# Gates turned and spread over the whole array in the last stage of a graph network on one core

## The chip, the cores and the metric

The kernel runs on one core of one Trainium2 chip. The metric is the device time of one execution in microseconds; lower is better.

## What is computed

Four layers with residuals over 6250 nodes of 256 features and 100000 edges: a mean-aggregating graph layer, a mixture of eight experts, a graph attention layer, and a last mixture of four small experts beside a shared network. The change lies in the last layer alone. Cut to it, for each node (x is the layer's input, before which the attention sums are divided out):

```python
h = _layernorm(x)
gates = softmax(h @ gW + gb)                       # 4 experts
topv, topi = top_k(gates, 2)
topw = softmax(topv)
shared = relu(relu(h @ sW1 + sb1) @ sW2 + sb2) @ sW3 + sb3
expert = relu(relu(h @ eW1[e] + eb1[e]) @ eW2[e] + eb2[e]) @ eW3[e] + eb3[e]
out = x + shared + sum(topw[k] * expert[topi[k]] for k in (0, 1))
```

## The kernel before, in words

The nodes are held in 49 tiles of 128. The last stage (from L2054) handles them in groups of 3, 4 and then six times 7 tiles (`TG`), in rounds. A round `r` runs three things beside each other, step by step: it finishes group `r` (VectorE divides the attention sums, adds the residual and takes the moments: `scale`, `add`, `moments`, `variance`, `normal`), it turns and gates group `r-1` (`turn`, `gate` on TensorE, two tiles a step, then the chain `gates_a`, `gates_b`, `gates_c` on VectorE with two exponentials on ScalarE), and it runs the networks of group `r-2`, one tile a step. The order on each engine is written out by hand; engines wait for each other by semaphores.

TensorE's work for a tile `t` in a step, in this order:

- `turn_gates` (L2240 to L2244): waits for the group's gates, then turns them. `GP[:, t, :]` holds for 128 nodes 39 columns of bf16: for each of four experts three bf16 parts of its gate, each three times (36 columns, `GK`), and three columns of ones (`KB` = 39). It is the stationary operand, a bf16 identity the moving one, so the result `pGT` has 39 rows.
- `second_layers`: the shared layer (L2229) and the expert layer (L2236). The latter writes 64 of the 128 rows at a time, two experts to a pair.
- `spread_gates` (L2251): two matmuls with the stationary `pick` (39 rows, ones where a row belongs to the expert) and the moving `GT`, the bf16 copy of `pGT` that ScalarE makes (L2316). They give each expert's gate on the 64 rows of that expert (`pGB`). VectorE multiplies the second layer's output `E2` with it (`gated`, L2490).
- `first_layers` of tile `t+1` (L2215 shared, L2220 experts).
- `third_layers` (L2259 to L2264): the bias pass with the stationary `GT` (39 rows) and the moving `BT` (the parts of the biases), then the shared layer (L2261) and the expert pairs (L2264).

With a group to be turned, `turn` (L2198) stands ahead of `turn_gates` and ahead of `first_layers`, and `gate` (L2205) ahead of `spread_gates` and of `third_layers`. Each f32 matmul shows as two records in the trace, each bf16 one as one.

On ScalarE, a step of tile `t` is the copy of `pGT` (L2316), the second layer's relus (L2318, L2321), in one step of a round the root (L207) and the exponential of the gates (L2329), each with a table load, and then the first layer's relus of tile `t+1` (L2310). VectorE builds `pick`, `BT` and the ones of `GP` in `tables` (L2370 to L2394) in round 1.

Of the kernel before, what the change touches and what calls it, by code (L numbers as in the profile page):

```python
# [11 lines left out]
P = 128  # L12
ALU = mybir.AluOpType
# [4 lines left out]
BF16 = mybir.dt.bfloat16  # L18
# [5 lines left out]
UNROLL = 7  # L24
# [63 lines left out]
def build(nc, z, a, out):  # L88
    N, D, NT, KD, Q, NS, R = z.N, z.D, z.NT, z.KD, z.Q, z.NS, z.R
# [35 lines left out]
    def make(ctx):  # L125
        def sb(name, shape, dt=F32):
            return ctx.enter_context(nc.sbuf_tensor(name, shape, dt))

        def ps(name, shape, dt=F32):
            return ctx.enter_context(nc.psum_tensor(name, shape, dt))  # L130

        def sem(name):
            one = ctx.enter_context(nc.semaphore(name))
            spent.append(one.num)
            return one

        return sb, ps, sem

    with top:
        sb, _, sem = make(top)  # L140

        s_gath_l0 = [sem(f"s_gath_l0_{k}") for k in range(R)]
# [91 lines left out]
        with edge:  # L234
            sb, ps, sem = make(edge)
# [64 lines left out]
            with ExitStack() as ctx:  # L300
                sb, ps, sem = make(ctx)
# [126 lines left out]
            with ExitStack() as ctx:  # L428
                sb, ps, sem = make(ctx)
# [219 lines left out]
        with ExitStack() as ctx:  # L649
            sb, ps, sem = make(ctx)  # L650
# [547 lines left out]
        with route:  # L1198
            sb, ps, sem = make(route)
# [8 lines left out]
            with ExitStack() as ctx4:  # L1208
                sb, ps, sem = make(ctx4)
# [81 lines left out]
            sb, ps, sem = make(route)  # L1291
# [7 lines left out]
            with ExitStack() as ctx:  # L1299
                sb, ps, sem = make(ctx)  # L1300
# [220 lines left out]
            with ExitStack() as ctx:  # L1521
                sb, ps, sem = make(ctx)
# [169 lines left out]
        with late:  # L1692
# [8 lines left out]
            with ExitStack() as ctx:  # L1701
                sb, ps, sem = make(ctx)
# [347 lines left out]
            H1, H2, HS = a["eb1"].shape[0], a["eb2"].shape[0], a["sb1"].shape[1]  # L2050
            sb, ps, sem = make(late)
# [7 lines left out]
            PAIRS = FE // 2  # L2059
# [6 lines left out]
            with ExitStack() as ctx:  # L2066
                sb, ps, sem = make(ctx)
                TG = (3, 4) + (UNROLL,) * ((NT - 7) // UNROLL)
                NTG = len(TG)
                TF = [sum(TG[:g]) for g in range(NTG + 1)]  # L2070
# [19 lines left out]
                E2g = sb("E2g", [P, PAIRS, P])  # L2090
                GK = 9 * FE
                KB = GK + 3
                GP = sb("GP", [P, NT, KB], BF16)
                GT = sb("GT", [KB, 2, P], BF16)
                rest = sb("rest11", [P, 2, UNROLL, FE])
                ident_b = sb("ident_b", [P, P], BF16)
                pick = sb("pick", [KB, PAIRS, 2, H2], BF16)
                braw = sb("braw", [KB, 3, D])
                bpart = sb("bpart", [KB, 3, D], BF16)
                BT = sb("BT", [KB, D], BF16)  # L2100
                dig = sb("dig", [KB, 3])
                who = sb("who", [KB, FE])
                eb2p = sb("eb2p", [P, PAIRS])
# [4 lines left out]
                pE2 = ps("pE211", [P, 512])[:, 0:PAIRS * P].rearrange("p (q n) -> p q n", n=P)  # L2108
                pG = ps("pG11", [P, 512])
                pGB = pG[:, 0:PAIRS * P].rearrange("p (q n) -> p q n", n=P)  # L2110
                pGT = pG[0:KB, PAIRS * P:(PAIRS + 1) * P]
                pSo = [ps(f"pSo11{i}", [P, 512]) for i in range(2)]
                s_w = sem("s_w10")
                s_const = sem("s_const10")
# [15 lines left out]
                s_gp = sem("s_gp11")  # L2130
                s_gt = sem("s_gt11")
# [25 lines left out]
                with nc.Block() as block:  # L2157
# [32 lines left out]
                    def _(pe):  # L2190
# [47 lines left out]
                                mm.then_inc(s_l2, 1)  # L2238

                        def turn_gates(t):  # L2240
                            pe.wait_ge(s_gp, [t < e for e in TF[1:]].index(True) + 1)
                            if t:
                                pe.wait_ge(s_gts, t)
                            nc.tensor.matmul(pGT, GP[:, t, :], ident_b[:], start=True, stop=True).then_inc(s_gt, 1)  # L2244

                        def spread_gates(t):
                            pe.wait_ge(s_gts, t + 1)
# [2 lines left out]
                            for q in range(PAIRS):  # L2250
                                mm = nc.tensor.matmul(pGB[:, q, :], pick[:, q].rearrange("k h n -> k (h n)"), GT[:, t % 2, :],  # L2251
                                                      start=True, stop=True)
                            mm.then_inc(s_gb, 1)

                        def third_layers(t):
                            if t >= 2:
                                pe.wait_ge(s_add, t - 1)
                            o_ = pSo[t % 2][:, 0:D]
                            nc.tensor.matmul(o_, GT[:, t % 2, :], BT[:], start=True, stop=False)  # L2259
                            pe.wait_ge(s_r2, t * N2 + 1)  # L2260
# [36 lines left out]
                    def _(act):  # L2297
# [14 lines left out]
                        def second_layers(t):  # L2312
                            act.wait_ge(s_gt, t + 1)
                            if t:
                                act.wait_ge(s_l3, t)
                            nc.scalar.activation(GT[:, t % 2, :], pGT, ACT.Copy).then_inc(s_gts, 1)  # L2316
                            act.wait_ge(s_l2, t * N2 + 1)
# [46 lines left out]
                    @block.vector  # L2364
                    def _(dve):
                        loc = Local(dve, s_dve)
                        dve.wait_ge(s_const, 1)
                        dve.wait_ge(s_w, 32)

                        def tables():  # L2370
                            dve.wait_ge(s_w11, 16 * NLOAD)
                            loc.tick(nc.vector.memset(GP[:, :, GK:KB], 1.0))
                            loc.tick(nc.vector.tensor_copy(ident_b[:], ident[:]))
                            for half in range(2):
                                rows = slice(half * H2, (half + 1) * H2)
                                loc.tick(nc.vector.tensor_copy(eb2p[rows], eb2[rows, half:FE:2]))
                            for j in range(3):
                                loc.tick(nc.vector.tensor_reduce(dig[:, j:j + 1], ident[0:KB, j:KB:3], AX_X, ALU.add))
                            for e in range(FE):
                                loc.tick(nc.vector.tensor_reduce(who[:, e:e + 1], ident[0:KB, 9 * e:9 * e + 9:3], AX_X,  # L2380
                                                                 ALU.add))
                            for j in range(3):
                                loc.link(nc.vector.tensor_copy(bpart[:, j], braw[:, j]))
                                if j < 2:
                                    loc.link(nc.vector.tensor_tensor(braw[:, j + 1], braw[:, j], bpart[:, j], ALU.subtract))
                            for q in range(PAIRS):
                                for half in range(2):
                                    e = 2 * q + half
                                    loc.tick(nc.vector.tensor_copy(pick[:, q, half], who[:, e:e + 1].to_broadcast([KB, H2])))
                            loc.link(nc.vector.tensor_scalar(BT[:], bpart[:, 0], dig[:, 0:1], None, ALU.mult))  # L2390
                            for j in (1, 2):
                                loc.link(nc.vector.scalar_tensor_tensor(out=BT[:], in0=bpart[:, j], scalar=dig[:, j:j + 1],
                                                                        in1=BT[:], op0=ALU.mult, op1=ALU.add))
                            dve.sem_inc(s_set, 1)  # L2394

                        def scale(t, g):
# [67 lines left out]
                        def gates_c(g):  # L2464
                            n = TG[g]
                            wide = lambda v: v.unsqueeze(2).to_broadcast([P, n, FE])
                            p0, p1, got = pr[:, 0, 0:n], pr[:, 1, 0:n], G4[:, TF[g]:TF[g + 1]]
                            dve.wait_ge(s_ed2, g + 1)
                            loc.link(nc.vector.tensor_scalar(p0, p1, 1.0, None, ALU.add))
                            loc.link(nc.vector.reciprocal(p0, p0))  # L2470
                            loc.link(nc.vector.tensor_tensor(p1, p1, p0, ALU.mult))
                            loc.tick(nc.vector.tensor_tensor(got, sel[:, 0, 0:n], wide(p0), ALU.mult))
                            loc.link(nc.vector.tensor_tensor(eq[:, 0:n], sel[:, 1, 0:n], wide(p1), ALU.mult))
                            loc.link(nc.vector.tensor_tensor(got, got, eq[:, 0:n], ALU.add))
                            left = got
                            for i in range(3):
                                thirds = GP[:, TF[g]:TF[g + 1], 0:GK].rearrange("p t (e i j) -> p t e i j", i=3, j=3)[
                                    :, :, :, i]
                                loc.link(nc.vector.tensor_copy(thirds, left.unsqueeze(3).to_broadcast([P, n, FE, 3])))
                                if i < 2:  # L2480
                                    loc.link(nc.vector.tensor_tensor(rest[:, i, 0:n], left, thirds[:, :, :, 0], ALU.subtract))
                                    left = rest[:, i, 0:n]
                            dve.sem_inc(s_gp, 1)
# [12 lines left out]
                        for r in range(NTG + 2):  # L2496
# [3 lines left out]
                            if r == 1:  # L2500
                                tables()
# [27 lines left out]
                            if tg and sg + 2 >= steps:  # L2529
                                gates_c(r - 1)  # L2530
# [44 lines left out]
```

## Time and profile before

| what | us |
|---|---|
| median of 3 runs | 3503.57 |
| lowest and highest run | 3503.41, 3505.68 |
| the profiled execution, its own time | 3500.79 |
| its span, first to last instruction | 3499.0 |
| TensorE matmul busy in the span | 2759.6 |
| VectorE, ScalarE busy | 1661.3, 1174.6 |

The last stage takes the span from some 3109 us on. Times in the rows are counted from the span's start. A shape such as `39*128` is rows by columns of the part of the array that the record uses, as the stationary operand gives it. A matmul's end is modelled, so records overlap in the timeline; their starts are what is read.

### The profile page before, as it was taken

What the parts mean: (1) busy time and instruction counts of PE and PEld (TensorE: products, weight loads), DVE (VectorE), ACT (ScalarE), POOL (GpSimd) and SP (SyncE); (2) the same over time, 40 slices, a digit from 0 to 9 for tenths busy, and PEclk for the clock granted to TensorE, in tenths of its full rate; (3) what the DMA queues carried; (4) which work ended last, traced back from release to release, by engine and by line L of the source; (5) the groups of instructions that cost most, each with busy time, mean ns of one, the idle gap of its engine ahead of it and who ended that gap; (6) DMA issues with size and microseconds to landing.
All of it is one profiled execution on the core that took longest, in us unless ns stands there. A gap on an engine that the chain in (4) does not pass through costs nothing. (4 is left out here: it accounts for less than half of the span.)

```text
span 3499.0 us, 54559 instructions
## 1 busy us (share of the span) xinstructions
PE 2759.6 (79%) x12865; PEld 2243.3 (64%) x12866; DVE 1661.3 (47%) x4450; ACT 1174.6 (34%) x4242; POOL 1718.7 (49%) x1812
## 2 busy tenths in 40 slices
PE   1777888888876799999999536777777776768999
PEld 1556666666664688888888424555555554547887
DVE  5233445454457211111111646777777777765441
ACT  4010000000011122222222345556556556534554
POOL 2777777777770222222222047777777777600000
PEclk8898889898887899999999777888888887878999
DMA  6333333333331222222211544444444444300000
GB/s 211 105 107 115 109 110 110 110 111 109 110 110 28 85 85 86 89 83 91 86 62 60 166 126 111 109 110 109 111 109 110 110 110 111 95 18 15 21 21 22
DMA packets 157913, 328.20 MB, mean 94 GB/s; under 512 B 40279, under 2 KB 95640, under 8 KB 153608
## 3 DMA queue, kind: packets, MB, share of 16 engines
q0 software_dynamic: 85824, 236.38, 23.9%
q1 hardware_dynamic: 56444, 76.49, 6.5%
q10 hardware_dynamic: 15468, 13.35, 1.2%
q8 instruction: 66, 1.08, 0.1%
q14 instruction: 111, 0.91, 0.1%
HBM read 286.32 MB, written 41.86 MB: 94 GB/s over the span
## 5 line engine op out<-in xcount | busy, mean ns | idle before, releaser
L611 POOL DMA_INDIRECT G<-g_rows,srcT x784 | 741.9, 946 | 370.0 <-issue 229.7
L611 POOL DMA_INDIRECT G<-h_rows,srcT x784 | 753.1, 961 | 238.7 <-issue 237.2
L1798 PE MATMUL pS<-G,O 128*128 x2336 | 655.5, 448 | 37.6 <-issue 28.9
L804 PE MATMUL pS<-G,O 128*128 x2336 | 566.3, 406 | 118.8 <-SPq L791 66.0
L1798 PEld LDWEIGHTS pS<-G,O 128*128 128x128 f32 x2336 | 509.2, 220 | 184.8 <-issue 59.3
L804 PEld LDWEIGHTS pS<-G,O 128*128 128x128 f32 x2336 | 473.9, 205 | 207.7 <-issue 130.4
L1867 ACT ACTIVATE G<-G 128x32 f32<-128x32 f32 x2352 | 503.2, 307 | 0.0
L1465 ACT ACTIVATE HE<-pH,b1s 128x256 f32<-128x256 f32 x432 | 204.5, 473 | 584.9 <-PE pH L1427 584.9
L1427 PE MATMUL pH<-XT,w1s 128*128 128x256 f32 x1728 | 384.9, 382 | 1.2 <-SPq L1398 1.2
L1437 PE MATMUL pY<-w2s,HE 128*128 128x256 f32 x1728 | 381.9, 380 | 0.0
L1356 POOL DMA_INDIRECT y_rows<-YE,yidx x108 | 109.3, 1012 | 528.4 <-DVE YE L1492 511.9
L1427 PEld LDWEIGHTS pH<-XT,w1s 128*128 128x128 f32 x1728 | 330.9, 192 | 46.5 <-issue 1.6
L1437 PEld LDWEIGHTS pY<-w2s,HE 128*128 128x128 f32 x1728 | 324.6, 190 | 41.3
L913 ACT ACTIVATE HT<-pT 128x512 f32<-128x512 f32 x49 | 29.2, 596 | 809.1 <-PE pT L818 808.9
L1808 PE MATMUL pA<-ident,SCO 128*64 128x128 f32 x196 | 52.1, 422 | 285.2 <-ACT SCO L1849 285.2
L1956 DVE SCALAR_TENSOR_TENSOR O<-iota_bank,tile_base,dstT 128x1024 f32<-128x1024 f32 x146 | 187.4, 1284 | 170.7 <-PE pS L1798 126.5
L624 DVE SCALAR_TENSOR_TENSOR O<-iota_bank,tile_base,dstT 128x1024 f32<-128x1024 f32 x149 | 191.2, 1283 | 134.3 <-issue 133.3
L1808 PEld LDWEIGHTS pA<-ident,SCO 128*64 128x64 f32 x196 | 26.3, 159 | 295.8 <-ACT SCO L1849 292.3
L1051 DVE TENSOR_TENSOR ACC<-ACC,pS 128x257 f32 x146 | 61.9, 424 | 319.0 <-PE pS L804 319.0
L1480 DVE COPY XT<-pX 128x512 f32<-128x512 f32 x55 | 38.0, 691 | 346.1 <-PE pX L1413 346.1
L1492 DVE TENSOR_TENSOR YE<-pY,b2s 128x256 f32<-128x256 f32 x108 | 40.8, 419 | 317.5 <-PE pY L1437 317.5
L2036 DVE TENSOR_TENSOR G<-G,pM 128x2560 f32<-128x2560 f32 x49 | 138.3, 2823 | 35.3 <-ACT pM L1861 33.0
(328 smaller groups left out, 3188.0 us busy)
## 6 DMA issues: line engine op xcount, KB each, us to landing
w1s<-in_W_dram SPq DMA_DIRECT2D x16, 1024.0 KB, 5.0
w2s<-in_W_dram SPq DMA_DIRECT2D x16, 1024.0 KB, 7.7
G<-h_rows,srcT POOLq DMA_INDIRECT x784, 2.8
Y<-y_rows SPq DMA_DIRECT2D x49, 256.0 KB, 4.5
G<-g_rows,srcT POOLq DMA_INDIRECT x784
g_rows<-OUT SPq DMA_DIRECT2D x49, 132.0 KB, 2.3
h_rows<-ACC SPq DMA_DIRECT2D x7, 896.0 KB, 4.1
out_dram<-X SPq DMA_DIRECT2D x48, 128.0 KB
```

The source lines that it names most:

```text
L611: pool.indirect_dma_start(out=G[:, c % (ring * Q), 0:width], out_offset=None, in_=rows, in_offset=bass.IndirectOffsetOnAxis(ap=srcT[:, c:c ...
L624: return nc.vector.scalar_tensor_tensor(out=O[:, k], in0=iota_p[:].unsqueeze(1).to_broadcast([P, Q, P]), scalar=base, in1=dstT[:, bass.ds( ...
L804: mm = nc.tensor.matmul(pS[k][:, 0:W], O[:, k, q, :], G[:, bass.ds((s % R0) * Q + q, 1), :].rearrange("p a d -> p (a d)"), start=(q == 0), ...
L1356: pool.indirect_dma_start(out=y2_rows, in_=YE[:, k, h, :], in_offset=None, out_offset=bass.IndirectOffsetOnAxis(ap=yidx[:, k, h:h + 1], ax ...
L1427: mm = nc.tensor.matmul(pH[b % 3][:, 0:z.TOK], w1s[:, k, m, b * P:(b + 1) * P], XT[:, k, m, :], start=(m == 0), stop=(m == KD - 1))
L1437: mm = nc.tensor.matmul(pY[h][:, 0:D], HE[:, b, h * P:(h + 1) * P], w2s[:, k, b, :], start=(b == 0), stop=(b == KH - 1))
L1465: nc.scalar.activation(HE[:, b, :], pH[b % 3][:, 0:z.TOK], ACT.Relu, bias=b1s[:, k, b:b + 1]).then_inc(s_relu, 1)
L1798: mm = nc.tensor.matmul(pS[:, bass.ds((w % BANKS) * BANK, NR)], O[:, k, q, :], G[:, bass.ds((s % R) * Q + q, 1), 0:NR].rearrange("p a d -> ...
L1808: tr = nc.tensor.transpose(pA[0:64, j * P:(j + 1) * P], SCO[:, k % 2, j].rearrange("p f r -> p (f r)"), ident[:])
L1867: loc.tick(nc.scalar.activation(part[:, 0:HC], part[:, 0:HC], ACT.Copy, scale=part[:, HC:HW]))
L1956: nc.vector.scalar_tensor_tensor(out=O[:, k], in0=iota_p.unsqueeze(1).to_broadcast([P, Q, P]), scalar=tile_base[:, bass.ds(w0 + k + 2, 1)] ...
L2036: loc.tick(nc.vector.tensor_tensor(c[:, :, :, 0:HC], c[:, :, :, 0:HC], w.unsqueeze(3).to_broadcast([P, BC - SHARE, HEADS, HC]), ALU.mult))
```

## The change

`GP`, `pick`, `GT` and `BT` get all 128 rows or columns. What lies outside the 39 in use is zero, cleared once on VectorE at the head of the block. `GP` no longer keeps all 49 tiles but two groups of up to 7, so `gates_c` waits, from the third group on, until the group before last has been turned. `pGT` and the copy `GT` have 128 rows. The columns of every matmul, their number and their order stay.

```diff
-                GP = sb("GP", [P, NT, KB], BF16)
-                GT = sb("GT", [KB, 2, P], BF16)
+                GP = sb("GP", [P, 2, UNROLL, P], BF16)
+                GT = sb("GT", [P, 2, P], BF16)
...
-                pick = sb("pick", [KB, PAIRS, 2, H2], BF16)
+                pick = sb("pick", [P, PAIRS, 2, H2], BF16)
...
-                BT = sb("BT", [KB, D], BF16)
+                BT = sb("BT", [P, D], BF16)
...
-                pGT = pG[0:KB, PAIRS * P:(PAIRS + 1) * P]
+                pGT = pG[:, PAIRS * P:(PAIRS + 1) * P]
...
                         def turn_gates(t):
-                            pe.wait_ge(s_gp, [t < e for e in TF[1:]].index(True) + 1)
+                            g = [t < e for e in TF[1:]].index(True)
+                            pe.wait_ge(s_gp, g + 1)
                             if t:
                                 pe.wait_ge(s_gts, t)
-                            nc.tensor.matmul(pGT, GP[:, t, :], ident_b[:], start=True, stop=True).then_inc(s_gt, 1)
+                            nc.tensor.matmul(pGT, GP[:, g % 2, t - TF[g], :], ident_b[:], start=True, stop=True).then_inc(s_gt, 1)
...
                         loc = Local(dve, s_dve)
+                        loc.tick(nc.vector.memset(GP[:], 0.0))
+                        loc.tick(nc.vector.memset(pick[:], 0.0))
+                        loc.link(nc.vector.memset(BT[:], 0.0))
+                        loc.tick(nc.vector.memset(GP[:, :, :, GK:KB], 1.0))
                         dve.wait_ge(s_const, 1)
                         dve.wait_ge(s_w, 32)
 
                         def tables():
                             dve.wait_ge(s_w11, 16 * NLOAD)
-                            loc.tick(nc.vector.memset(GP[:, :, GK:KB], 1.0))
...
-                                    loc.tick(nc.vector.tensor_copy(pick[:, q, half], who[:, e:e + 1].to_broadcast([KB, H2])))
-                            loc.link(nc.vector.tensor_scalar(BT[:], bpart[:, 0], dig[:, 0:1], None, ALU.mult))
+                                    loc.tick(nc.vector.tensor_copy(pick[0:KB, q, half], who[:, e:e + 1].to_broadcast([KB, H2])))
+                            loc.link(nc.vector.tensor_scalar(BT[0:KB], bpart[:, 0], dig[:, 0:1], None, ALU.mult))
...
                             left = got
+                            if g >= 2:
+                                dve.wait_ge(s_gt, TF[g - 1])
                             for i in range(3):
-                                thirds = GP[:, TF[g]:TF[g + 1], 0:GK].rearrange("p t (e i j) -> p t e i j", i=3, j=3)[
+                                thirds = GP[:, g % 2, 0:n, 0:GK].rearrange("p t (e i j) -> p t e i j", i=3, j=3)[
```

On TensorE, one tile without a turned input stands like this before (a row is the matmul, its result, operands and the result's shape; `pG` is the bank of `pGT` and `pGB`):

```order
L2264 MATMUL pSo<-eW,E2g 128x256 x2
L2244 MATMUL pG<-ident_b,GP 39x128
L2229 MATMUL pS<-S,sW 128x128 x2
L2236 MATMUL pE<-E,eW 64x128 x4
L2251 MATMUL pG<-GT,pick 128x128 x2
L2215 MATMUL pS<-ACC,sW 128x128 x4
L2220 MATMUL pE<-ACC,eW 128x128 x8
L2259 MATMUL pSo<-BT,GT 128x256
```

And in the changed kernel, whose lines lie one further from the turning on:

```order
L2265 MATMUL pSo<-eW,E2g 128x256 x2
L2245 MATMUL pG<-ident_b,GP 128x128
L2229 MATMUL pS<-S,sW 128x128 x2
L2236 MATMUL pE<-E,eW 64x128 x4
L2252 MATMUL pG<-GT,pick 128x128 x2
L2215 MATMUL pS<-ACC,sW 128x128 x4
L2220 MATMUL pE<-ACC,eW 128x128 x8
L2260 MATMUL pSo<-BT,GT 128x256
```

Nothing moves there; the result of the turning has 128 rows instead of 39. The rows of the operands, which grow as well at L2251 and L2259, do not show in such a row.

On VectorE, the head of the stage in the changed kernel (`RS` are the reciprocals of the attention sums):

```order
L2368 MEMSET GP 128x896
L2369 MEMSET pick 128x128
L2370 MEMSET BT 128x128
L2371 MEMSET GP 128x14x3
L2419 TENSOR_SCALAR RS<-ACC 128x24
L2420 RECIPROCAL RS<-RS 128x24
```

Before, the first of these six places was the row `L2415 TENSOR_SCALAR RS<-ACC 128x24`; the four clears are new there, and a clear of 128x49x3 at the head of the tables is gone. The bf16 clears are counted in words of four bytes.

## Rows read from the trace of the kernel before

**Rows 1.** Busy time by stretch: us, PE, PEld, DVE, ACT, POOL (instructions), PEclk, DMA share, GB/s

```profile
3140.00:3240.00 100.00, 85.64 (x592) 73.04 (x592) 49.65 (x178) 40.68 (x130) 0.00 (x0) 0.87 0.04 14
3240.00:3490.00 250.00, 250.00 (x1891) 209.71 (x1890) 95.06 (x349) 133.62 (x426) 0.00 (x0) 1.00 0.06 21
```

**Rows 2.** Timeline, PE, a tile without turn: start, us, engine, line, op, tiles, shapes

```profile
3392.86 0.38 PE L2264 MATMUL pSo<-eW,E2g 128*128 128x256 f32 x1
3393.17 0.23 PE L2244 MATMUL pG<-ident_b,GP 128*39 128x128 bf16 x1
3393.34 0.71 PE L2229 MATMUL pS<-S,sW 128*128 128x128 f32 x4
3393.98 0.66 PE L2236 MATMUL pE<-E,eW 128*64 128x128 f32 x8
3394.57 0.28 PE L2251 MATMUL pG<-GT,pick 39*128 39x128 bf16 x2
3394.78 1.16 PE L2215 MATMUL pS<-ACC,sW 128*128 128x128 f32 x8
3395.78 1.95 PE L2220 MATMUL pE<-ACC,eW 128*128 128x128 f32 x16
3397.66 0.28 PE L2259 MATMUL pSo<-BT,GT 39*128 39x256 bf16 x1
3397.87 0.70 PE L2261 MATMUL pSo<-sW,S 128*128 128x256 f32 x2
3398.40 1.03 PE L2264 MATMUL pSo<-eW,E2g 128*128 128x256 f32 x4
3399.36 0.23 PE L2244 MATMUL pG<-ident_b,GP 128*39 128x128 bf16 x1
```

**Rows 3.** Timeline, PE, the middle of a tile with two turned inputs

```profile
3366.73 0.61 PE L2205 MATMUL pT<-gW,ACC 128*128 128x4 f32 x4
3367.27 0.28 PE L2251 MATMUL pG<-GT,pick 39*128 39x128 bf16 x2
3367.49 0.44 PE L2198 MATMUL pT<-ident,IN 128*128 128x128 f32 x2
3367.76 1.06 PE L2215 MATMUL pS<-ACC,sW 128*128 128x128 f32 x8
3368.65 1.95 PE L2220 MATMUL pE<-ACC,eW 128*128 128x128 f32 x16
```

**Rows 4.** Timeline, PE, bf16 matmuls of an earlier stage

```profile
745.79 0.28 PE L829 MATMUL pO<-b,ones_b 3*128 3x256 bf16 x1
746.01 0.85 PE L835 MATMUL pL<-B,A 128*128 128x400 bf16 x4
746.69 1.48 PE L827 MATMUL pO<-W,HT 128*128 128x256 f32 x6
```

**Rows 5.** Waits, 3140 us to the end: us in total, times, longest

```profile
PE pG L2244 <- DVEq L2483: 13.7, 2, 7.6
```

**Rows 6.** Groups of instructions on ACT, 3240 us to the end

```profile
L207 ACT ACT_TABLE_LOAD x4 | 5.1, 1283 | 0.1
```

**Rows 7.** Timeline, ACT, the step with the table loads

```profile
3388.50 0.62 ACT L2321 ACTIVATE E<-pE,eb2p 128x128 f32<-128x128 f32 x2 [0.23 <-PE pE L2236]
...
3392.58 1.14 ACT L2310 ACTIVATE E<-pE,eb 128x128 f32<-128x128 f32 x4
3393.58 0.27 ACT L2316 ACTIVATE GT<-pG 39x128 bf16<-39x128 f32 x1
```

**Rows 8.** One line's instructions, a clear on DVE: ns min/median/max, first and last start

```profile
L1886 DVE MEMSET ACC<- x1: 10838/10838/10838, 2051.8 to 2051.8; 128x12936 f32 x1
```

**Rows 9.** Timeline, DVE, head of the last stage

```profile
3113.62 0.18 DVE L2415 TENSOR_SCALAR RS<-ACC 128x24 f32<-128x24 f32 x1 [4.28 <-DMA gb<-in_gb_dram]
```

**Rows 10.** Timeline, PE and its weight loads (PEld), first layers of a tile

```profile
3388.59 1.16 PE L2215 MATMUL pS<-ACC,sW 128*128 128x128 f32 x8
3389.48 1.87 PEld L2220 LDWEIGHTS pE<-ACC,eW 128*128 128x128 f32 x16
```

More of the change, by code:

```diff
@@ L2388, in tables @@
                                     e = 2 * q + half
-                                    loc.tick(nc.vector.tensor_copy(pick[:, q, half], who[:, e:e + 1].to_broadcast([KB, H2])))
-                            loc.link(nc.vector.tensor_scalar(BT[:], bpart[:, 0], dig[:, 0:1], None, ALU.mult))
+                                    loc.tick(nc.vector.tensor_copy(pick[0:KB, q, half], who[:, e:e + 1].to_broadcast([KB, H2])))
+                            loc.link(nc.vector.tensor_scalar(BT[0:KB], bpart[:, 0], dig[:, 0:1], None, ALU.mult))
                             for j in (1, 2):
-                                loc.link(nc.vector.scalar_tensor_tensor(out=BT[:], in0=bpart[:, j], scalar=dig[:, j:j + 1],
-                                                                        in1=BT[:], op0=ALU.mult, op1=ALU.add))
+                                loc.link(nc.vector.scalar_tensor_tensor(out=BT[0:KB], in0=bpart[:, j], scalar=dig[:, j:j + 1],
+                                                                        in1=BT[0:KB], op0=ALU.mult, op1=ALU.add))
                             dve.sem_inc(s_set, 1)
```

## The prediction

> **What bounds it now.** I read the granted clock and busy time by stretch first. In the steady part of the last stage (3240 to 3490 us) TensorE is busy for 250.00 of 250.00 us at a granted clock of 1.00, its 2.4 GHz level, while ScalarE is busy for 133.62 and VectorE for 95.06; from 3140 to 3240 it has 85.64 of 100 [rows 1]. So in this stage time is what TensorE spends per tile.
>
> The timeline of TensorE shows where. A tile without a turned input takes 6.19 us, from one turning of the gates (3393.17) to the next (3399.36) [rows 2]. The free pace stands in another tile: eight 128-column f32 records take 3367.76 to 3368.65, 0.111 us each [rows 3]; a 256-column one takes twice that, 0.22. Against this pace, time is lost at each record where the shape of the array changes: `128*39` (turning), `128*64` (second expert layer), `39*128` (spreading and bias). Into such a shape the engine drains, and the first weights of the next shape are loaded with nothing beside them:
>
> - Turning. The last 256-column record starts at 3392.86, the turning 0.31 later instead of 0.22; the turning holds 0.17; L2229's four records take 0.64 up to L2236, though 4 x 0.111 is 0.44 [rows 2].
> - Spreading. Two records hold 0.21; then L2215's eight take 1.00 instead of 0.89 [rows 2].
> - Bias. L2220's sixteen take 1.88 instead of 1.78, the bias record holds 0.21, L2261's two take 0.53 instead of 0.44 [rows 2].
>
> **The change, part by part.** It removes no matmul and moves none; it gives these four records per tile (one turning, two spreading, one bias) the shape `128*128`, which their neighbours have, except for L2236. That a whole-array bf16 record hands over to a whole-array f32 one without a drain is shown earlier in this kernel: four records of 400 columns take 746.01 to 746.69, 0.17 each, which is 400 columns at 2.4 GHz, and the f32 record follows at once. The three-row record before them holds 0.22 for its 256 columns [rows 4], as the bias record here does with 0.21. The other direction, whole-array f32 into whole-array bf16, no row shows. Bounds: nothing (as the exit), or the 0.09 of the drain as now. I take nothing, since a drain of about that size stands between L2229 and L2236 where only the shape differs and both are f32 [rows 2].
>
> Tile without a turn, worked out:
>
> - Turning: drain ahead 0.09 goes. Its own 0.17 falls to 0.11, because L2229's f32 weights need 0.11 to load and the 128 bf16 columns only 0.05; if those weights hide as well it is 0.05. L2229's first weights are then loaded beside the turning: 0.10 goes, while 0.10 of drain into L2236 stays. Together 0.25.
> - Spreading: the switch out of L2236 stays. Two records fall from 0.21 to 0.17, and L2215's 0.10 goes: 0.14.
> - Bias: 0.10 ahead, 0.21 to 0.11, and 0.09 behind: 0.30.
>
> That is 0.69. In a tile with two turned inputs the spreading stands behind the gate's four records (0.54 instead of 4 x 0.11), holds 0.22 instead of 0.17, and the two turns behind it take 0.27 instead of 0.22 [rows 3]: 0.08 + 0.05 + 0.05 = 0.18, and the bias behind four such records loses a little less. It comes to 0.70. I take **0.70 us for every tile**.
>
> Tiles that count: 49 less three. In the rounds of three and four tiles TensorE waits 13.7 us in two pieces for VectorE's gate chain ahead of the turning [rows 5]; what the last tile of each saves only lengthens that wait. The last tile of all waits for ScalarE and VectorE instead of drains. 46 x 0.70 = 32.2 us.
>
> Given back: in four rounds (four table loads for the root [rows 6]) ScalarE's chain is nearly as long as TensorE's. It starts at 3388.50 with the second layer's relus and runs through two table loads to the end of the E relus at 3393.72 [rows 7]; L2236, which reads them, starts at 3393.98 [rows 2], 0.26 later. TensorE would come there 0.70 sooner, so it waits 0.70 - 0.26 plus some 0.05 for the hand-over, 0.5. Four times is 2.0 us. VectorE's product of gates and E2 is next in line there; I leave it at nothing.
>
> Costs elsewhere. The copy of the turned gates on ScalarE now has 128 partitions at the same 128 columns: 0.27 [rows 7], against 0.29 for each E relu of that column count (1.14 for four) [rows 7]. It ends at 3393.85, its reader starts at 3394.57 [rows 2]: at most 0.02 more, under 0.7 of cover. The four clears stand on VectorE at the head of the block: 896 + 128 + 128 + 42 elements at 0.84 ns (10838 ns for 12936 [rows 8]) are 1.0 us, and some 0.3 for starts. VectorE waits there 4.28 us for a load anyway [rows 9], so nothing; without that cover 1.3 us. The clear taken out of the tables gives back under 0.1. The new wait in the gate chain asks for tiles two groups back, which the round before has turned: no wait, and behind it only the three casts are queued. No DMA is added or moved.
>
> Sum: 32.2 - 2.0 = **30.2 us**. Against the profiled execution, 3500.79 us, that is 3470.6; that execution stands 2.8 under the median of the runs, 3503.57, and against the median the sum gives 3473.4. I forecast **3473**.
>
> **Rivals.** What the runs of this kernel can tell from no change is about 0.2%, 7 us.
>
> 1. Entry into bf16 drains whatever the shape. Then 0.09 stays at the turning and at the bias: 0.52 x 46 = 24, less 1.3 of stalls: 3481. No row excludes it.
> 2. Whole-array weights are not loaded ahead. Then the bf16 weights stand open at turning and bias (0.10 each), and the three f32 loads behind show their 0.11 on top, 0.22 more than in my sum after what I left for them: 0.28 x 46 = 13 us, 3490. Against it: L2220's whole-array loads begin at 3389.48 [rows 10], while L2215's last whole-array record is still running, as the load of every record in that stream is 0.19 long at a pace of 0.11. (The Trainium skill, page "TensorE: Matmul & The Clock Gate", Part 3, "What overlaps and what doesn't", states that a weight load overlaps matmuls in flight only when its row group differs. By that rule this change loses its overlap and this rival's time is the one to expect; the loads of the trace, all rows behind all rows, do not follow it.)
> 3. ScalarE or VectorE takes over as the bound of every tile and halves the gain: 16 us, 3487. Against it: 133.62 and 95.06 us busy in 250 [rows 1]; for it, the 0.26 above.
> 4. The drain has another cause than the shape, or the shape does not come out as written: no change, 3503.6. Against it: L2229 into L2236.
> 5. Slower: entry from whole-array f32 into whole-array bf16, the unseen direction, costs more than what it replaces. Two entries a tile (turning, bias) must cost over 0.35 each to eat the 0.70; at 0.45 the tile is 0.20 longer, 46 x 0.20 = 9 us, 3513. For it only that no row shows it; against it the free exit [rows 4] and that no drain here exceeds 0.1.
>
> **How the numbers follow.** Chances: forecast 0.79, rivals 0.07, 0.05, 0.04, 0.03, 0.02. Faster by over 0.2%: 0.79 + 0.07 + 0.05 + 0.04 = 0.95; within: 0.03; slower: 0.02. The forecast's own bounds: with the f32 weights hidden behind turning and spreading too, 0.80 x 46 = 37 without stalls, 3464 counted from the profiled execution; with 0.60 a tile and the stalls, 3478. The range goes from 3463 to 3486, which takes in rival 1 and leaves out 2, 4, 5 and most of 3, some 0.13.
>
> **What would show it.** Right: turning, spreading and bias read `128*128`; 5.5 us from turning to turning in a tile without a turn; L2229 starts about 0.11 after the turning, L2261 0.11 after the bias; the drain around L2236 is left; four waits of some 0.5 ahead of L2236 for the E relus. Wrong: 0.3 still open ahead of turning or bias (rivals 1, 5), their weight load beginning only as the record before ends (rival 2), or idle TensorE in front of L2264 in most tiles (rival 3).

## The result and the profile after

The median of four executions is 3466.44 us (3465.74 to 3471.46), before 3504.15: a ratio of 0.990, interval 0.9888 to 0.9912. Timed again in more rounds (last experiment) it is 0.991, interval 0.9896 to 0.9923. The profiled execution took 3471.46 us, its span 3469.7. It is the slowest of the four, and the profiled one before (3500.79) lies below all four of its median; so the stage is compared by its own rows.

Busy time by stretch in the changed kernel answers to [rows 1]: from 3240 us on TensorE still fills the stage at its 2.4 GHz level (granted clock 1.00), and VectorE and ScalarE are not near it.

```profile
3140.00:3240.00 100.00, 82.53 (x616) 75.19 (x617) 53.50 (x200) 44.56 (x143) 0.00 (x0) 0.85 0.04 14
3240.00:3460.00 220.00, 220.00 (x1862) 199.76 (x1862) 93.29 (x338) 130.93 (x416) 0.00 (x0) 1.00 0.07 23
```

A tile without a turn, TensorE's timeline, answers to [rows 2] (the lines lie one further from the turning on):

```profile
3417.34 0.22 PE L2245 MATMUL pG<-ident_b,GP 128*128 128x128 bf16 x1
3417.40 0.66 PE L2229 MATMUL pS<-S,sW 128*128 128x128 f32 x4
3417.99 0.66 PE L2236 MATMUL pE<-E,eW 128*64 128x128 f32 x8
3418.58 0.28 PE L2252 MATMUL pG<-GT,pick 128*128 128x128 bf16 x2
3418.71 1.11 PE L2215 MATMUL pS<-ACC,sW 128*128 128x128 f32 x8
3419.65 1.95 PE L2220 MATMUL pE<-ACC,eW 128*128 128x128 f32 x16
3421.44 0.27 PE L2260 MATMUL pSo<-BT,GT 128*128 128x256 bf16 x1
3421.55 0.60 PE L2262 MATMUL pSo<-sW,S 128*128 128x256 f32 x2
3421.98 1.03 PE L2265 MATMUL pSo<-eW,E2g 128*128 128x256 f32 x4
3422.85 0.22 PE L2245 MATMUL pG<-ident_b,GP 128*128 128x128 bf16 x1
```

From turning to turning it is 5.51 us here (5.50 in most tiles), instead of 6.19. The bias record starts 1.79 after L2220 (before 1.88) and holds 0.11 (0.21); L2262's two take 0.43 (0.53); L2265's four take 0.87 up to the turning (0.96). L2215 takes 0.94 (1.00), the two spreading records 0.13 (0.21). The drains around L2236 are still there: 0.59 for four records of L2229 (4 x 0.111 is 0.44), 0.59 for L2236.

The middle of a tile with two turned inputs answers to [rows 3]:

```profile
3350.66 0.61 PE L2205 MATMUL pT<-gW,ACC 128*128 128x4 f32 x4
3351.12 0.27 PE L2252 MATMUL pG<-GT,pick 128*128 128x128 bf16 x2
3351.23 0.39 PE L2198 MATMUL pT<-ident,IN 128*128 128x128 f32 x2
3351.46 1.06 PE L2215 MATMUL pS<-ACC,sW 128*128 128x128 f32 x8
3352.35 1.95 PE L2220 MATMUL pE<-ACC,eW 128*128 128x128 f32 x16
```

From the gate to L2215 it is now 0.80, before 1.03. The weight loads of the changed kernel show why the entry is free:

```profile
3416.48 0.62 PEld L2265 LDWEIGHTS pSo<-eW,E2g 128*128 128x128 f32 x3
3417.13 0.10 PEld L2245 LDWEIGHTS pG<-ident_b,GP 128*128 128x128 bf16 x1
3417.35 0.53 PEld L2229 LDWEIGHTS pS<-S,sW 128*128 128x128 f32 x4
```

The load of the turning begins at 3417.13, 0.21 ahead of its matmul at 3417.34, while L2265 still streams. Before, it began only together with its matmul, at 3399.36 [rows 2]:

```profile
3399.36 0.10 PEld L2244 LDWEIGHTS pG<-ident_b,GP 128*39 128x39 bf16 x1 [0.33 <-issue]
```

The stage as a whole stands in one row each, the turning's first and last start of 49 (before, then after):

```profile
L2244 PE MATMUL pG<-ident_b,GP x49: 232/233/298, 3139.9 to 3490.6; 128*39 128x128 bf16 x49
```

```profile
L2245 PE MATMUL pG<-ident_b,GP x49: 219/219/311, 3142.4 to 3461.4; 128*128 128x128 bf16 x49
```

350.7 us became 319.0: **31.7 us less in the stage**. The two spans differ by 29.3, since the first turning, behind stages whose code did not change, came 2.5 later in this execution.

The clears on VectorE answer to [rows 9]:

```profile
3112.67 0.81 DVE L2368 MEMSET GP<- 128x896 uint32 x1 [0.75 <-PEq L1759]
...
3113.85 0.09 DVE L2371 MEMSET GP<- 128x42 bf16 x1
3116.18 0.18 DVE L2419 TENSOR_SCALAR RS<-ACC 128x24 f32<-128x24 f32 x1 [2.23 <-DMA gb<-in_gb_dram]
```

They take 3112.67 to 3113.94, 1.27 us, and VectorE then still waits 2.23 for the same load.

### The profile page after: what moved, and what is told of

Its sections match the earlier page's. It is cut to its first block and busy times, and to the rows that moved or that the text cites. A ratio compares the mean times of both kernels' runs of the same rounds, so it can differ in the third digit from the quotient of the medians.

```text
span 3469.7 us, 54568 instructions
## 1 busy us (share of the span) xinstructions
PE 2724.2 (79%) x12865; PEld 2232.6 (64%) x12866; DVE 1663.6 (48%) x4453; ACT 1175.3 (34%) x4242; POOL 1717.3 (49%) x1812
```

## The experiments

Times are set against runs of the kernel before on the same chip, 3501.55 us in the first four, 3501.34 in the next four, 3504.22 in the last. For most the stage is read as above, by the turning's first and last start.

**Layout alone.**

```diff
-                            nc.tensor.matmul(pGT, GP[:, g % 2, t - TF[g], :], ident_b[:], start=True, stop=True).then_inc(s_gt, 1)
+                            nc.tensor.matmul(pGT, GP[:, g % 2, t - TF[g], 0:KB], ident_b[:], start=True, stop=True).then_inc(s_gt, 1)
...
-                            nc.tensor.matmul(o_, GT[:, t % 2, :], BT[:], start=True, stop=False)
+                            nc.tensor.matmul(o_, GT[0:KB, t % 2, :], BT[0:KB], start=True, stop=False)
```

(and the same slices for `pGT`, the copy and the spreading)

> All of the change but the shape: the wide buffers, the four clears, the two-group ring and its wait stay, while turning, spreading and bias use 39 rows or columns again. Theory (each switch of the array's shape costs): the time of the kernel before, within 3 us, and 6.19 us per tile without a turn, 7.46 with. Rival (buffers, clears or their places in memory make part of the gain, since the medians moved by 37.7 us and the last stage's tiles only by some 32): 4 to 6 us less than before.

3500.35 us, ratio 0.9993 (0.9984 to 1.0002); the stage 350.9:

```profile
L2245 PE MATMUL pG<-ident_b,GP x49: 233/234/297, 3141.9 to 3492.8; 128*39 128x128 bf16 x49
```

Buffers, clears, ring and the new wait are worth nothing that these runs can tell.

**One part at a time.** Two of the three parts get the 39-row slices above; where the copy writes 39 rows only, `GT` is cleared once.

> Only the turning uses the whole array; spreading and bias use 39 rows. Theory: 0.25 us less per tile, 46 x 0.25 = 11.5 us less than before, 3492; a tile without a turn takes 5.94 us. Rival (the drain comes from the change between f32 and bf16): no change, since the types stay as they were.

> Only the bias pass uses the whole array; turning and spreading use 39, and the unused rows of the turned gates are cleared once. Theory: 0.30 us less per tile without a turn, 0.27 with, some 13 us less than before, 3491; a tile without a turn takes 5.89 us. Rival (types, not shape): no change.

> Only the spreading uses the whole array. Theory: the switch out of the second expert layer stays, so only 0.14 us less per tile without a turn and 0.18 with, some 7 us less than before, 3497; a tile without a turn takes 6.05 us. The three parts alone should add up to the change, 31 to 32 us. Rival (one switch out of the chain gives nothing unless its neighbours go too): under 3 us here, and the three parts add up to well under 30.

Turning: 3492.02 us, 0.9970 (0.9959 to 0.9982). Bias: 3487.11, 0.9956 (0.9943 to 0.9970). Spreading: 3492.63, 0.9972 (0.9961 to 0.9982). Their stages, in this order:

```profile
L2245 PE MATMUL pG<-ident_b,GP x49: 219/219/315, 3137.3 to 3477.4; 128*128 128x128 bf16 x49
```

```profile
L2245 PE MATMUL pG<-ident_b,GP x49: 233/234/297, 3142.2 to 3480.5; 128*39 128x128 bf16 x49
```

```profile
L2245 PE MATMUL pG<-ident_b,GP x49: 233/234/297, 3137.0 to 3479.9; 128*39 128x128 bf16 x49
```

340.1, 338.3 and 342.9 us: 10.6, 12.4 and 7.8 less than 350.7, 30.8 together, against 31.7 for all three. A tile without a turn takes 5.94, 5.89 and 6.05 us, as expected; the three savings add up to 0.69. Each part pays alone, though its types stay beside f32 as before; so the type change is not what drains.

**Half the padding.** The slices are 0:64 in place of 0:KB.

> Turning, spreading and bias are padded to 64 rows or columns instead of 128 (zeros in 39 to 63); all else as in the change. Theory (it is the shape of the array that costs, not how much of it is empty): no gain, the time of the kernel before within 3 us, 6.19 us per tile without a turn. Rival (the cost goes with the empty rows): about a third of the gain, 10 us, 5.97 us per tile.

3501.03 us, 0.9999 (0.9990 to 1.0008); the stage 351.3:

```profile
L2245 PE MATMUL pG<-ident_b,GP x49: 243/243/316, 3137.1 to 3488.4; 128*64 128x128 bf16 x49
```

Halfway to the neighbours' shape nothing is gained, so it is not the number of empty rows that costs. No width between 64 and 128 was tried.

**The last switch removed too.**

```diff
-                                    mm = nc.tensor.matmul(pE2[half * H2:(half + 1) * H2, q, :], eW2[:, e, :], E1[:, e, :],
-                                                          start=True, stop=True)
+                                    mm = nc.tensor.matmul(pE2[:, q, :], eW2w[:, e].rearrange("p h n -> p (h n)"), E1[:, e, :],
+                                                          start=(half == 0), stop=(half == 1))
```

(`eW2w` holds each expert's 64 columns in its half of a cleared block of 128)

> The change, and the second expert layer made whole as well: each expert's 64 columns stand in a zeroed block of 128 and the two experts of a pair add up in the same bank, so no switch of shape is left in the stage. Theory: the two switches save 0.3 us per tile, but the two halves of a pair no longer run beside each other, eight records of 0.11 one after the other instead of four pairs: from L2229's last record to the spreading 0.11 + 8 x 0.11 = 1.0 instead of 0.79, 0.2 us more per tile, 9 to 10 us slower than the change. Rival (every switch of shape is worth removing): 0.3 x 46 = 14 us faster than the change.

3475.97 us, 0.9924 (0.9910 to 0.9937), 25.4 less than before, where the change gained 32.5 in its second timing; the stage takes 322.6, 3.6 more than with the change. The rest of the difference lies within the interval of the ratio. Neither the rival's time nor the full 9 us came. Its timeline, a tile without a turn:

```profile
3420.77 0.22 PE L2246 MATMUL pG<-ident_b,GP 128*128 128x128 bf16 x1
3420.82 0.66 PE L2230 MATMUL pS<-S,sW 128*128 128x128 f32 x4
3421.32 1.06 PE L2237 MATMUL pE<-E,eW2w 128*128 128x128 f32 x8
3422.22 0.28 PE L2253 MATMUL pG<-GT,pick 128*128 128x128 bf16 x2
...
3426.47 0.22 PE L2246 MATMUL pG<-ident_b,GP 128*128 128x128 bf16 x1
```

The drains are gone (L2230's four take 0.50), but the eight records take 0.90 instead of 0.59, and the tile 5.70 instead of 5.50, the 0.2 expected. With two turned inputs a tile is only 0.11 longer, 6.82 against 6.71, since the gate's four records behind the second layer lose their drain as well (0.37 instead of 0.46); and the first tiles of the early rounds are shorter (see the last section), which is why it is 3.6 and not 9.

**The same idea where TensorE waits.**

```diff
-            b3 = sb("b3", [3, D], BF16)
-            ones_b = sb("ones_b", [3, P], BF16)
+            b3 = sb("b3", [P, D], BF16)
+            ones_b = sb("ones_b", [P, P], BF16)
```

(`b3` is cleared, then its first 3 rows are written as before)

> The change, and the same idea in the first layer: its bias pass of 3 rows (L829, 49 times) gets 128 rows, 125 of them zero. It costs 0.10 of drain ahead, 0.10 in itself and 0.10 behind, 14.7 us of TensorE's time. Theory (removed drains only pay where TensorE sets the pace): TensorE waits for gathered rows in this stage, so 0 to 3 us faster than the change. Rival (drains pay wherever they stand): some 14 us faster than the change.

3469.82 us, 0.9911 (0.9896 to 0.9926): 31.5 less than before, as the change alone. In the first layer the bias record now hands over at once:

```profile
746.27 1.89 PE L827 MATMUL pO<-W,HT 128*128 128x256 f32 x8
748.00 0.27 PE L829 MATMUL pO<-b,ones_b 128*128 128x256 bf16 x1
748.11 0.84 PE L835 MATMUL pL<-B,A 128*128 128x400 bf16 x4
```

0.11 for it, where [rows 4] have 0.22. The stage is no shorter for it; the first and last of the 49 bias records, before and here:

```profile
L829 PE MATMUL pO<-b,ones_b x49: 277/278/391, 168.4 to 1096.0; 3*128 3x256 bf16 x49
L829 PE MATMUL pO<-b,ones_b x49: 272/273/421, 166.1 to 1097.0; 128*128 128x256 bf16 x49
```

That is 927.6 us before and 930.9 here; two profiles of the change alone have 929.1 and 930.6. TensorE is busy for 824.36 of the 1060 us from 80 to 1140 before, so what it saves there goes into waiting. Which wait takes it up is not shown: the two largest came to 137.2 us before and to 143.0 here, but to 147.1 and 135.1 in those two profiles, whose first layer is that of before.

**The table loads left out.**

```diff
-                            ln_group_root(TF[g], TF[g + 1]).then_inc(s_root, 1)
+                            nc.scalar.activation(lnt[:, 2, TF[g]:TF[g + 1]], lnt[:, 0, TF[g]:TF[g + 1]], ACT.Copy).then_inc(s_root, 1)
```

> The change, with the square root of the variance in the last stage left out (a copy on ScalarE in its place), so its four table loads and those of the exponential behind them go. Theory (the 0.27 us too long in four tiles is ScalarE's chain of table loads): the four steps of 5.77 us fall to 5.50, some 1.1 us in all. Rival (VectorE's gate chain or its product is what TensorE waits for there): they stay.

This kernel leaves out the square root, so its output is not the layer's; only its times are read. One execution took 3467.63 us. Its stage takes 317.9, 1.1 less than the first profile of the change. The tile that took 5.77 takes 5.50, once in each of the four rounds:

```profile
3242.35 0.22 PE L2245 MATMUL pG<-ident_b,GP 128*128 128x128 bf16 x1
...
3247.85 0.22 PE L2245 MATMUL pG<-ident_b,GP 128*128 128x128 bf16 x1
```

So the 0.27 is ScalarE's chain.

**The change again.**

> The change as it is, timed again in more rounds. Theory (the last stage alone gives the gain, 31.7 us in the two profiles, and what the first medians showed above that is the spread of the stages ahead of it): 31 to 33 us less than before. Rival (part of the gain lies outside the last stage): 36 to 39 us less, as at first.

3471.69 us against 3504.22: 32.5 less. The stage is 318.7:

```profile
L2245 PE MATMUL pG<-ident_b,GP x49: 219/219/314, 3144.5 to 3463.2; 128*128 128x128 bf16 x49
```

In the nine profiles that have the same code ahead of the stage, the first turning comes at 3137.0 to 3144.5 us. That spread is larger than the 6 us by which the first medians (37.7 apart) exceeded the stage's gain. So those 6 us probably lie ahead of the stage, but this is not shown: of the first four executions only one has a profile.

## Why the prediction held, and where it did not

- **Bound by TensorE.** It held: 250 of 250 us before, 220 of 220 after; with that rival 3 falls.
- **The drain comes from the shape.** Shown by the single parts and by the half padding. Rival 1 (entry into bf16 drains whatever the shape) and rival 5 fall: L2260 starts 0.11 after L2220's last record, as any record of that stream. Rival 4 (another cause than the shape) falls with the gain itself and with the half padding, which has zero rows too but the shape `128*64`, and stays at 0.9999.
- **Weights ahead of their matmul.** Rival 2 falls: the whole-array load of the turning begins 0.21 before its matmul, beside a whole-array matmul. (The rule of the Trainium skill weighed there, page "TensorE: Matmul & The Clock Gate", "What overlaps and what doesn't", would have had it wait; the trace disagrees with it in this stage too.)
- **Tile without a turn:** 0.69 forecast, 0.69 measured. Inside it the order differs: L2229 follows the turning by 0.06, not 0.11, and its second record follows the first by 0.165 instead of 0.11, as the load for it needs its 0.11 behind the first. The sum is the same.
- **Tile with two turned inputs:** 0.70 forecast, 0.75 measured. The term that was too small is the spreading, 0.18: it gave 0.23, since the two spreading records hold 0.11 (3351.12 to 3351.23) and not the 0.17 left to them. The gate's records in front fell by the 0.08 put in, from 0.54 to 0.46, though the sum's own figures, 0.54 against 4 x 0.11, make 0.10.
- **Given back to ScalarE:** 2.0 us forecast, 1.1 measured. The step that failed is the one on L2236 and the E relus. It took the end of the fourth relu as what L2236 waits for; its four matmuls wait for one expert each, and can begin with the first. The rows of the changed kernel, ScalarE first:

```profile
3240.96 0.63 ACT L2322 ACTIVATE E<-pE,eb2p 128x128 f32<-128x128 f32 x2 [0.23 <-PE pE L2236]
3241.60 1.28 ACT L207 ACT_TABLE_LOAD   x1
...
3244.55 0.61 ACT L2311 ACTIVATE S<-pS,sb 128x128 f32<-128x128 f32 x2
3245.05 1.14 ACT L2311 ACTIVATE E<-pE,eb 128x128 f32<-128x128 f32 x4
```

```profile
3245.11 0.22 PE L2245 MATMUL pG<-ident_b,GP 128*128 128x128 bf16 x1
3245.30 0.68 PE L2229 MATMUL pS<-S,sW 128*128 128x128 f32 x4
3245.91 0.76 PE L2236 MATMUL pE<-E,eW 128*64 128x128 f32 x8
3246.61 0.29 PE L2252 MATMUL pG<-GT,pick 128*128 128x128 bf16 x2
```

  The E relus end at 3246.19; L2236 starts at 3245.91, before that. L2229 waits 0.13 for the S relus (0.19 instead of 0.06), and L2236 is drawn out by 0.11 (0.70 instead of 0.59): 0.24 of the 0.27.
- **Tiles that count:** the first seven intervals took 71.3 us before (3139.9 to 3211.1) and 67.9 after (3142.4 to 3210.3): 3.3 less, where 5 x 0.70 = 3.5 was forecast.
- **Hidden costs:** the clears are hidden, and the layout alone changes nothing. The copy of the turned gates takes 0.28 us (median), 0.27 before, and the new wait does not appear among VectorE's waits.
- **The sum:** 30.2 us forecast, 31.7 measured in the stage: 0.9 too much for ScalarE and 0.05 to 0.07 too little for each of 19 tiles with turned inputs, less what the early tiles and the tiles without a turn missed. The forecast of 3473 stands 6.6 above the first median and 1.3 above the second. As a difference, 30.2 stands against 37.7 and 32.5; that 3473 lies so near the second median is in part luck, as the runs before stood 0.7 higher there.

## What to carry to other kernels

A small matmul between whole-array ones costs more than its columns: here 0.25 us (turning) to 0.30 us (bias) for one excursion into another shape, most of it drain and uncovered weights. Zero rows up to the neighbours' exact shape removed that at no cost that these runs show. It pays where TensorE sets the pace; in the first layer, where it waits, it gained nothing. Padding to 64 gained nothing either. A small shape that runs two halves beside each other can be worth its two drains: 0.59 us here, against 0.90 for eight whole-array records.

## What was not expected of the hardware

After each wait of the early rounds (ahead of the first, fourth and eighth turning) TensorE comes back at a granted clock of 0.50, its 1.2 GHz level. When the clock rises differs between these kernels. Granted clock is the last column but two; the first turning stands at 3142.4 in the changed kernel and at 3143.8 in the one with the second layer whole:

```profile
3146.30:3148.30 2.00, 2.00 (x11) 2.00 (x11) 1.40 (x5) 0.67 (x3) 0.00 (x0) 0.50 0.01 4
3148.30:3150.30 2.00, 2.00 (x18) 2.00 (x17) 0.00 (x0) 0.34 (x2) 0.00 (x0) 0.83 0.00 0
```

```profile
3145.80:3147.80 2.00, 2.00 (x18) 2.00 (x18) 0.35 (x2) 0.94 (x3) 0.00 (x0) 0.80 0.00 0
3147.80:3149.80 2.00, 2.00 (x20) 2.00 (x20) 1.40 (x5) 0.69 (x3) 0.00 (x0) 1.00 0.02 4
```

With the second layer whole the clock rises sooner after the first turning, and the step from the first turning to the second takes 8.1 us instead of 9.8. Both had waited for VectorE before and were busy since. In the other three profiles that have the stage of the change (first layer, no root, second timing) the step takes 9.6 to 9.8 us, so the early rise stands in one profile only. Why it rises sooner was not tried.
